# Graph attention on one Trainium2 core: the product of attention weights and features takes all 128 feature columns instead of one head's 32

## The chip, the cores and the metric

The program runs on one core of a Trainium2 chip. The metric is the device time of one execution in microseconds (us). Most executions of one kernel agree within 0.3%.

## What is computed

`x` has 2048 rows of 128 features, `adj` is a 2048 x 2048 graph. Four blocks follow each other, each adding to `x`:

```python
x = x + L0_gnn(layernorm(x), adj, W, a, gamma, beta)   # graph attention, 4 heads of 32 features
x = x + L0_ffn(layernorm(x), ...)                      # product keys: top-k picks, gathered keys and values, causal attention
x = x + L1_gnn(layernorm(x), adj, H_v)                 # graph softmax over adj * score
x = x + L1_ffn(layernorm(x), ...)                      # 32 experts, one for each row
```

The change is in the first one:

```python
h = (x @ W).reshape(n, 4, 32)
e = leaky_relu(src[:, :, None] + dst.T[None, :, :], 0.2)     # src, dst: h times the halves of a
attn = softmax(where(adj[:, None, :] > 0, e, -9e15), axis=-1)
out = einsum('nhm,mhd->nhd', attn, h)                        # head h uses columns 32h to 32h+31 of its row
```

## The kernel before

The 2048 rows are 16 tiles of 128. All engines run hand-written streams that meet in semaphores, and `plan_steps` (line 23) lays down one order of items for all of them: `graph` (the four graph heads of one tile in a row, for tiles 0 and 1), `step` (one of four steps of a tile), `own` and `end`. A step holds up to three strands of different tiles: one graph head `m`, the picks of top keys `p` (almost all of it on VectorE, DVE in the profile), and two heads of causal attention of tile `q`. There are 64 graph heads (16 tiles by 4). The first eight run in `graph`, the others one to a step; the last is done at about 2496 us. `tail_tensor` then does the last two blocks.

Between these strands stand `fetch` calls (line 679). GpSimd (POOL) gathers rows of a table from DRAM into `ring`, four slots of four gathers each, and `sum_pair` on TensorE weights and sums two slots (L668) and so frees them. GpSimd waits for TensorE when all four slots are full, TensorE waits for the gathers when they are empty.

A graph head goes like this. TensorE writes masked logits into `wide` (`show_head`, L742 and L743, bf16); ScalarE (ACT) bends them (L941); DVE adds and takes the row maximum (L1145); ACT takes the exponential (L947). Then comes `sum_head` on TensorE, which calls `turn_and_sum`: 16 blocks of 128 x 128 weights are transposed, four at a time, into one of two PSUM buffers `turn` (L687), ACT copies each four to `pt_sb` (L892), and TensorE multiplies each block, as stationary operand, with the features of the same 128 neighbours, as moving operand, and sums all 16 in PSUM `acc` (L696). An f32 transpose is one record in the trace and an f32 product is two, so that one head shows 16 records of L687 and 32 of L696. DVE waits for the sum in `graph_head_out` (L1156), scales the 32 columns into `g_out`, and goes on with its own stream; behind it in a step stands `pick_pairs`, the second half of the picks. `sum_head` of the next head waits for that read already (`after(pe, gat_out, m)`).

The same `turn_and_sum` serves the causal attention (L803, "values_of") and the last graph block in the tail (L343), with 128 columns of moving operand in both.

Of the kernel before, what the change touches and what calls it, by code (L numbers as in the profile page):

```python
# [12 lines left out]
P = 128  # L13
# [72 lines left out]
def build_network(nc, x, adj, W, WT, a, gamma, beta, WqpkT, pkT, Wq, kv_table, Wo, Hv,  # L86
# [3 lines left out]
    GH, GD = 4, 32  # L90
# [32 lines left out]
    with ExitStack() as ctx:  # L123
# [3 lines left out]
        def sem(name):  # L127
            return ctx.enter_context(nc.semaphore(name))

        def after(eng, s, n):  # L130
            if n > 0:
                eng.wait_ge(s, n)
# [5 lines left out]
        h_all = last3[:, 0:N]  # L138
# [121 lines left out]
        acc = ctx.enter_context(nc.psum_tensor("acc", [P, 512], F32))  # L260
# [6 lines left out]
        dst_shown, dst_used, gat_bent, gat_logit, gat_exp, gat_turned, gat_copied, gat_summed, gat_out = [  # L267
            sem("gat_" + n) for n in "shown used bent logit exp turned copied summed out".split()]
# [354 lines left out]
        def _(pe):  # L623
# [59 lines left out]
            def turn_and_sum(probs, widths, turned, copied, count, rhs, dst):  # L683
                def turns(q):
                    for b in range(widths[q]):
                        col = (4 * q + b) * P
                        mm = pe.transpose(turn[q % 2][:, b * P:(b + 1) * P], probs[:, col:col + P], ident[:, :])  # L687
                    mm.then_inc(turned, 1)

                turns(0)  # L690
                for q in range(len(widths)):
                    if q + 1 < len(widths):
                        turns(q + 1)
                    pe.wait_ge(copied, count + q + 1)
                    for b in range(widths[q]):
                        mm = pe.matmul(dst, pt_sb[:, q % 2, b * P:(b + 1) * P], rhs(4 * q + b),  # L696
                                       start=(q + b == 0), stop=(q == len(widths) - 1 and b == widths[q] - 1))
                return mm
# [47 lines left out]
            def sum_head(m, probs):  # L746
                s = m % STEPS
                pe.wait_ge(gat_exp, m + 1)
                after(pe, gat_out, m)
                turn_and_sum(probs, [4] * CH, gat_turned, gat_copied, m * CH,  # L750
                             lambda b: h_all[:, b * P + s * GD:b * P + (s + 1) * GD],
                             acc[:, 2 * P + s * GD:2 * P + (s + 1) * GD]).then_inc(gat_summed, 1)

            def graph(it):

                first = STEPS * it["g"]
                kept = it["kept"]
                for s in range(STEPS):
                    after(pe, dst_used, first + s)
                    show_head(first + s)  # L760
                    if s == 1:
                        fetch(it["fetch"][0])
                for s in range(STEPS):
                    turn_groups(it["turn"].get(s + 1, []))
                    kept += len(it["turn"].get(s + 1, []))
                    fetch(it["fetch"][s + 1])
                    after(pe, rows_out, kept)
                    sum_head(first + s, fast_dst[s])

            def step(it):  # L770
# [46 lines left out]
                if m is not None:  # L817
                    sum_head(m, masked_dst)
# [585 lines left out]
```

## Time and profile before

| | |
|---|---|
| median of 3 runs | 3371.64 us (3368.63 to 3379.38) |
| profiled execution, its time | 3383.6 us |
| its span (first to last instruction) | 3381.9 us |
| mean granted clock of TensorE | 0.77 of full speed |
| busy: PE, PEld, DVE, ACT, POOL | 2282.8, 1574.5, 1777.8, 1042.1, 1985.9 us |

PE is TensorE's matmul, PEld its weight load, which overlaps it. [...] No engine is busy throughout: the engines hand work to each other, and what counts in a stretch is who waits last.

### The profile page before, as it was taken

How to read it: one execution, taken by the hardware profiler on the slowest of the kernel's cores; microseconds unless marked ns; L12 is line 12 of the kernel's file. 1: busy time of each engine (PE TensorE's matmuls, PEld its weight loads, DVE VectorE, ACT ScalarE, POOL GpSimd, SP SyncE). 2: the span in 40 equal slices, each digit the busy share in tenths (PEclk: the TensorE clock that was granted, in tenths of full speed). 3: DMA queues.
4: the chain of work that ended last, by engine and by line, in shares of the span. 5: the costliest groups of instructions: out<-in, count | busy, mean ns of one | idle time of the engine just before them, and what ended most of it. 6: DMA issues, size and time to landing. Idle time of an engine off the chain costs nothing.

```text
span 3381.9 us, 42188 instructions
## 1 busy us (share of the span) xinstructions
PE 2282.8 (68%) x14066; PEld 1574.5 (47%) x14066; DVE 1777.8 (53%) x6185; ACT 1042.1 (31%) x1966; POOL 1985.9 (59%) x2078
## 2 busy tenths in 40 slices
PE   5356674756656676767686768686877676765776
PEld 4234453543434454545454545554544444444555
DVE  3636455362645555556565656565565555126543
ACT  3132232322223232424242433343432222222323
POOL 0054665747566677777777776767667777750000
PEclk7566665676666787879787988898888788887888
DMA  2023433424333344443434343434333434332110
GB/s 56 14 81 88 122 98 93 122 86 124 91 111 107 100 125 132 116 134 114 134 113 138 108 139 101 131 105 117 102 114 111 121 108 121 111 97 96 63 56 19
DMA packets 164632, 348.20 MB, mean 103 GB/s; under 512 B 38816, under 2 KB 91712, under 8 KB 160192
## 3 DMA queue, kind: packets, MB, share of 16 engines
q0 software_dynamic: 98624, 269.62, 27.9%
q1 hardware_dynamic: 65792, 75.90, 7.0%
q8 instruction: 112, 1.84, 0.2%
q14 instruction: 104, 0.85, 0.1%
HBM read 333.83 MB, written 11.53 MB: 102 GB/s over the span
## 4 chain that ended last, share of the span: by engine, by line
PE 33%; POOL 23%; DVE 20%; issue 11%; ACT 8%; DVEq 2%; DMA 2%; SPq 0%; ACTq 0%; POOLq 0%
POOL ring L617 23%; PE acc L696 12%; PE turn L687 6%; PE wide L799 3%; DVE kv L1145 3%; ACT att_p L941 2%; DMA ring<-in_kv_table,idxT 2%; PE rowsum L668 2%; PE wide L742 2%; PE wide L743 2%; ACT pt_sb L892 1%; DVE att_m L1173 1%; DVE pos L1216 1%; DVE sims L1208 1%; DVE pos L1210 1%
## 5 line engine op out<-in xcount | busy, mean ns | idle before, releaser
L617 POOL DMA_INDIRECT ring<-in_kv_table,idxT x2048 | 1975.3, 964 | 1036.5 <-issue 601.6
L696 PE MATMUL acc<-kv,pt_sb 128*128 128x32 f32 (+1 forms) x3968 | 639.8, 317 | 97.2 <-ACT pt_sb L892 96.9
L696 PEld LDWEIGHTS acc<-kv,pt_sb 128*128 128x128 f32 x3968 | 602.3, 234 | 146.5 <-ACT pt_sb L892 146.5
L668 PE MATMUL rowsum<-ring,w_block 128*32 128x256 f32 x4096 | 355.1, 458 | 297.6 <-DMA ring<-in_kv_table,idxT 292.8
L892 ACT ACTIVATE pt_sb<-turn 128x512 f32<-128x512 f32 (+2 forms) x608 | 328.2, 562 | 439.4 <-PE turn L687 438.5
L799 PE MATMUL wide<-kv,qT 128*128 128x512 f32 (+3 forms) x576 | 305.4, 671 | 159.6 <-DVE gs L1145 119.1
L668 PEld LDWEIGHTS rowsum<-ring,w_block 128*32 128x32 f32 x4096 | 108.3, 120 | 500.0 <-DMA ring<-in_kv_table,idxT 338.1
L687 PE MATMUL turn<-ident,kv 128*128 128x128 f32 x1280 | 236.8, 330 | 71.0 <-ACT kv L906 27.0
L799 PEld LDWEIGHTS wide<-kv,qT 128*128 128x128 f32 x576 | 124.5, 235 | 306.3 <-issue 306.3
L1173 DVE TENSOR_REDUCE att_m<-wide 128x1 f32<-128x128 f32 (+14 forms) x120 | 147.0, 1225 | 216.9 <-PE wide L799 211.8
L1145 DVE CUSTOM_DVE_ANT_0 kv<-wide,att_p 128x2048 f32<-128x2048 f32 x56 | 128.3, 2292 | 220.1 <-ACT att_p L941 220.1
L687 PE MATMUL turn<-ident,att_p 128*128 128x128 f32 x960 | 165.7, 309 | 112.0 <-ACT kv L906 98.7
L687 PEld LDWEIGHTS turn<-ident,kv 128*128 128x128 f32 x1280 | 190.3, 181 | 104.6 <-issue 74.7
L326 POOL DMA_DIRECT2D out<-ring x4 | 3.1, 772 | 352.9 <-DVE ring L489 352.9
L687 PEld LDWEIGHTS turn<-ident,att_p 128*128 128x128 f32 x960 | 126.3, 159 | 145.6 <-ACT kv L906 114.4
L947 ACT ACTIVATE kv<-kv,gs 128x2048 f32<-128x2048 f32 x64 | 128.0, 2000 | 126.7 <-DVE gs L1148 126.7
L1003 ACT ACTIVATE top_e<-top_d 128x32 f32<-128x32 f32 x64 | 14.7, 229 | 472.3 <-DVE top_d L1218 472.3
L899 ACT ACTIVATE sums_sb<-rowsum 128x256 f32<-128x256 f32 x128 | 48.9, 382 | 313.6 <-PE rowsum L668 313.6
L742 PE MATMUL wide<-kv,identb 128*128 128x512 bf16 x256 | 122.2, 477 | 26.5 <-DVE gs L1145 22.1
L994 ACT ACTIVATE att_p<-wide,att_nm 128x128 f32<-128x128 f32 (+14 forms) x120 | 133.6, 1113 | 14.7 <-DVE att_nm L1175 14.4
L1128 DVE TENSOR_TENSOR w_block<-wT,row_head 128x128 f32<-128x128 f32 x128 | 36.9, 289 | 166.1 <-PE rowsum L668 163.7
L1156 DVE TENSOR_SCALAR g_out<-acc,gs 128x32 f32<-128x32 f32 x64 | 16.1, 251 | 202.9 <-PE acc L696 201.1
(228 smaller groups left out, 3286.7 us busy)
## 6 DMA issues: line engine op xcount, KB each, us to landing
kv<-in_adj SPq DMA_DIRECT2D x32, 1024.0 KB, 5.0
ring<-in_kv_table,idxT POOLq DMA_INDIRECT x2048
wq_pair<-in_Wq SPq DMA_DIRECT2D x64, 128.0 KB
v_dram<-sums_sb SPq DMA_DIRECT2D x128, 64.0 KB
kv<-v_dram SPq DMA_DIRECT2D x16, 512.0 KB, 4.1
att_p<-in_Wo SPq DMA_DIRECT2D x16, 512.0 KB, 5.6
xt<-in_x SPq DMA_DIRECT2D x16, 64.0 KB
x_dram<-x SPq DMA_DIRECT2D x16, 64.0 KB
```

Of the source, the lines that this page charges most:

```text
L617: pool.indirect_dma_start(ring[:, slot, i, :], None, kv_table, bass.IndirectOffsetOnAxis(idxT[:, r % 3, u:u + 1], 0))\
L668: mm = pe.matmul(rowsum[32 * k:32 * k + 32, 0:ROW], w_block[:, at:at + 32], ring[:, slot, k, :], start=(tk == 0), stop=(tk == 3))
L687: mm = pe.transpose(turn[q % 2][:, b * P:(b + 1) * P], probs[:, col:col + P], ident[:, :])
L696: mm = pe.matmul(dst, pt_sb[:, q % 2, b * P:(b + 1) * P], rhs(4 * q + b), start=(q + b == 0), stop=(q == len(widths) - 1 and b == widths[q ...
L742: pe.matmul(wide[:, cols], identb[:, :], edge_hide[:, cols], start=True, stop=False)
L743: mm = pe.matmul(wide[:, cols], sel_head[:, m % STEPS, :], dst3[:, cols], start=False, stop=True)
L799: mm = pe.matmul(wide[:, c * 512:c * 512 + w * P], qT[:, h, :], kv[:, 4 * c:4 * c + w, h * P:(h + 1) * P], start=True, stop=True)
L892: act.activation(pt_sb[:, q % 2, 0:w * P], turn[q % 2][:, 0:w * P], ACT.Copy).then_inc(copied, 1)
L947: act.activation(probs, probs, ACT.Exp, bias=gs[:, s, 1:2], scale=SLOPE, accum_out=gs[:, s, 2:3]).then_inc(gat_exp, 1)
L994: act.activation(att_p[:, 0:q * P], wide[:, 0:q * P], ACT.Exp, bias=att_nm[:, h:h + 1], accum_out=att_sum[:, h:h + 1]).then_inc(p_made, 1)
L1145: dve.tensor_tensor_reduce(probs, wide[:, 0:N], bent, 1.0, -3e38, ALU.add, ALU.max, gs[:, s, 0:1]).then_inc(dst_used, 1)
L1173: dve.reduce_max(att_m[:, h:h + 1], wide[:, 0:q * P], AX)
```

## The change

In `sum_head` the moving operand becomes the whole feature block of the 128 neighbours instead of the head's 32 columns, and the result is 128 columns of `acc` instead of the head's 32. The other 96 columns hold products of this head's weights with the other heads' features, and nothing reads them: DVE still reads `acc[:, 2P + 32s : 2P + 32s + 32]`. The number of instructions, their order on all engines, the semaphores and the DMAs stay as they are; the moving size of 1024 products (2048 records of L696) changes from 128 x 32 to 128 x 128.

```diff
--- before.py
+++ after.py
@@ -748,8 +748,7 @@
                 pe.wait_ge(gat_exp, m + 1)
                 after(pe, gat_out, m)
                 turn_and_sum(probs, [4] * CH, gat_turned, gat_copied, m * CH,
-                             lambda b: h_all[:, b * P + s * GD:b * P + (s + 1) * GD],
-                             acc[:, 2 * P + s * GD:2 * P + (s + 1) * GD]).then_inc(gat_summed, 1)
+                             lambda b: h_all[:, b * P:(b + 1) * P], acc[:, 2 * P:3 * P]).then_inc(gat_summed, 1)
```

## Rows read from the trace of the kernel before

**Rows 1.** The page: busy time by engine, and clock in 40 slices of the span.

```profile
PE 2282.8 (68%) x14066; PEld 1574.5 (47%) x14066; DVE 1777.8 (53%) x6185; ACT 1042.1 (31%) x1966; POOL 1985.9 (59%) x2078
...
PEclk7566665676666787879787988898888788887888
```

**Rows 2.** The page: the chain that ended last, by engine and by line.

```profile
PE 33%; POOL 23%; DVE 20%; issue 11%; ACT 8%; DVEq 2%; DMA 2%; SPq 0%; ACTq 0%; POOLq 0%
POOL ring L617 23%; PE acc L696 12%; PE turn L687 6%; PE wide L799 3%; DVE kv L1145 3%; ACT att_p L941 2%; DMA ring<-in_kv_table,idxT 2%; PE rowsum L668 2%; PE wide L742 2%; PE wide L743 2%; ACT pt_sb L892 1%; DVE att_m L1173 1%; DVE pos L1216 1%; DVE sims L1208 1%; DVE pos L1210 1%
```

**Rows 3.** Line 696, all its records; durations are ns, least/median/most.

```profile
L696 PE MATMUL acc<-kv,pt_sb x3968: 195/276/582, 70.3 to 3002.5; 128*128 128x32 f32 x107, 128*128 128x128 f32 x92
L696 PE MATMUL acc<-xn1T,pt_sb x256: 274/275/582, 3077.8 to 3325.3; 128*128 128x128 f32 x128
```

**Rows 4.** Timeline of PE, tile 0's heads: start us, length us, work, idle before.

```profile
67.59 1.91 PE L687 MATMUL turn<-ident,kv 128*128 128x128 f32 x8
...
73.01 1.93 PE L696 MATMUL acc<-kv,pt_sb 128*128 128x32 f32 x16
...
85.65 1.94 PE L687 MATMUL turn<-ident,kv 128*128 128x128 f32 x8 [0.44 <-DVE g_out L1156]
...
92.49 3.46 PE L696 MATMUL acc<-kv,pt_sb 128*128 128x32 f32 x16
```

**Rows 5.** Stretches: us, then busy us (records) by engine, PEclk, DMA share, GB/s.

```profile
66.00:76.00 10.00, 8.73 (x59) 7.22 (x58) 2.84 (x6) 4.14 (x5) 0.00 (x0) 0.81 0.00 0
76.00:86.00 10.00, 9.31 (x46) 8.97 (x45) 0.32 (x2) 4.26 (x6) 0.00 (x0) 0.53 0.00 0
86.00:106.70 20.70, 20.25 (x96) 19.54 (x94) 0.32 (x2) 6.76 (x10) 0.00 (x0) 0.50 0.00 1
...
3092.00:3100.00 8.00, 7.17 (x47) 6.93 (x48) 5.30 (x8) 3.69 (x7) 0.00 (x0) 0.79 0.00 1
3100.00:3108.00 8.00, 6.20 (x51) 5.58 (x50) 1.27 (x6) 3.39 (x6) 0.00 (x0) 1.00 0.01 2
```

**Rows 6.** Timeline of PE in the tail, the same routine with 128 columns.

```profile
3084.62 1.09 PE L687 MATMUL turn<-ident,kv 128*128 128x128 f32 x8 [0.82 <-ACT kv L381]
...
3088.73 2.01 PE L696 MATMUL rowsum<-xn1T,pt_sb 128*128 128x128 f32 x16
3092.58 1.09 PE L687 MATMUL turn<-ident,kv 128*128 128x128 f32 x8 [1.84 <-ACT kv L381]
3093.92 1.97 PE L696 MATMUL acc<-xn1T,pt_sb 128*128 128x128 f32 x8 [0.25 <-ACT pt_sb L892]
...
3098.32 2.01 PE L696 MATMUL acc<-xn1T,pt_sb 128*128 128x128 f32 x16
```

**Rows 7.** DVE's idle before L1156, three stretches: 0:273, 273:1044.3, 1044.3:2550 (us, times).

```profile
  PE acc L696: 64.4, 8
...
  PE acc L696: 110.4, 20
...
  PE acc L696: 26.2, 13
```

**Rows 8.** Timelines of PE and DVE in two steps, around 510 and 727 us.

```profile
509.96 1.74 PE L687 MATMUL turn<-ident,kv 128*128 128x128 f32 x8 [1.03 <-ACT kv L947]
...
516.60 3.46 PE L696 MATMUL acc<-kv,pt_sb 128*128 128x32 f32 x16
...
520.10 0.25 DVE L1156 TENSOR_SCALAR g_out<-acc,gs 128x32 f32<-128x32 f32 x1 [5.39 <-PE acc L696]
...
728.63 0.25 DVE L1156 TENSOR_SCALAR g_out<-acc,gs 128x32 f32<-128x32 f32 x1 [0.87 <-PE acc L696]
```

**Rows 9.** Stretches of one tile each, tile 2 and tile 5; columns as before.

```profile
640.40:834.60 194.20, 120.64 (x700) 81.77 (x699) 96.53 (x363) 53.67 (x111) 121.32 (x128) 0.67 0.36 104
...
1206.20:1370.40 164.20, 112.17 (x733) 76.98 (x732) 96.97 (x358) 53.08 (x112) 125.21 (x129) 0.79 0.43 124
```

**Rows 10.** Waits from 273.1 to 1044.3: who for whom, us, times, longest.

```profile
POOL ring L617 <- PE rowsum L668: 153.4, 25, 24.4
```

## The prediction

> **What bounds the kernel now.** I read the page first: no engine is busy throughout, TensorE is at 68%, and its clock is low in the first third of the span (5 to 7 tenths) and high behind it (8 and 9) [rows 1]. The chain that ended last lies on TensorE for 33% and on GpSimd for 23%; line 696, the one that the change widens, has 12%, and line 687 before it 6% [rows 2]. So TensorE's time counts in places, and the question is where. The graph heads end in DVE's wait at L1156, and that wait, stretch by stretch, is the best map. In the first 273 us DVE waits there for all 8 heads, 64.4 us. From 273.1 to 1044.3 us, tiles 0 to 3, it waits for all 20 heads, 110.4 us. In the remaining 36 heads it waits 13 times, 26.2 us [rows 7]. The graph heads set the pace early, and hardly at all later.
>
> Why a head takes so long early is seen in the timeline. Tile 0's first head runs from 67.59 to 74.94 us, with its last 16 records in 1.93 us, 0.12 us each. Its third runs from 85.65 to 95.95 us (92.49 and 3.46), 10.30 us, with 16 records in 3.46 us, 0.22 us each [rows 4]. [...] There is no gap to blame: what the engine did before and while its clock was low was a dense stream of loads and products of 32 columns.
>
> The tail holds the counterpart, the same routine with 128 columns. Its head from 3092.58 us starts at the half clock behind an idle 1.84 us (8 records in 1.97 us), and rises within itself: its last 16 take 2.01 us, 0.126 each. It ends at 3100.33, after 7.75 us [rows 6]. PEclk is 0.79 there and 1.00 in the next stretch, where PE is busy for only 6.20 of 8 us [rows 5]. The head before it, at full clock, takes 6.12 us (3084.62 to 3090.74) [rows 6]. Fewer busy us, more columns, and the higher clock: I read from this that narrow products don't hold the clock, and wide ones do.
>
> [...]
>
> **The change part by part.** No instruction, wait, DMA or place in a queue changes. Three things do.
>
> *The products themselves.* Sixteen narrow records at full clock take 1.93 us [rows 4], sixteen wide ones 2.01 [rows 6]. The 0.08 us is the length of the last alone: the shortest narrow record is 195 ns, the shortest wide one 274 [rows 3]. [...] So 0 for 2048 records, and 0.08 us for the last one of each head that DVE waits for: 8 + 20 + 13 = 41 heads [rows 7], +3.3 us. At half clock it would be twice that for each.
>
> [...]
>
> *The clock in the two `graph` items, before 273 us.* Eight heads. DVE's 64.4 us over 8 [rows 7] are a mean of 8 us a head, and the timeline has five heads that run at half clock (tile 0's second to fourth, tile 1's third and fourth), the other three at full. These heads follow each other with 0.44 us of idle between [rows 4], so that a clock once high should stay, as it does in the tail. Each then takes 6.12 instead of 10.30 us, 4.18 less, and nothing else is there to hide it: DVE, ACT and, in tile 0, GpSimd wait. 5 x 4.18 = -20.9 us. The bounds are 5 x 2.55 (10.30 against 7.75, a head that has to raise the clock itself) = 12.8 and 20.9; I take the upper one because the first head in each item is at full clock already.
>
> *The clock in the steps.* In the 20 heads from 273.1 to 1044.3 us the timeline shows 15 whole heads at half clock and 5 at full, and one more at half behind them, so 16. The one at 509.96 us is typical: 10.10 us to the end of its last record at 520.06, and DVE waits 5.39 us for it. The step at 727 us, at full clock, shows what remains: 0.87 us [rows 8]. Removing a wait of 5.39 down to 0.87 allows 4.5 us a head, so that the saving isn't cut off by DVE's own work. In a step the products follow a pause (1.03 us here, longer ones before it) at half clock, so I price them by the tail's head that raises the clock itself: 10.10 - 7.75 = 2.35 us; full clock from the start would be 10.10 - 6.12 = 3.98. What follows a head in the step also runs a little faster if the clock is still up. I take 2.5, near the lower end: 16 x 2.5 = -40.0 us, with 37.6 and 63.7 as bounds.
>
> GpSimd could take this back, as its gathers have their own pace. Tile 5, where DVE waits little, takes 164.20 us with 125.21 us of GpSimd work; tile 2 takes 194.20 with 121.32 [rows 9]. A tile has 30 us of room before it comes down to the later ones' pace, and three or four heads need 10. From 273.1 to 1044.3 us GpSimd waits 153.4 us for TensorE to free slots [rows 10]: earlier sums release it earlier, and the saving passes through.
>
> *Later tiles* are at 8 and 9 tenths already [rows 1], and of their 26.2 us of waits I give nothing back, 0; at most 13 heads x 2 = 26.
>
> The sum: +3.3 - 20.9 - 40.0 = -57.6 us. Against the profiled execution's own 3383.6 us that is 3326. The median of the runs, 3371.64, lies 12 us under the profiled one, so 3314 us.
>
> **The rivals.** (a) *The clock doesn't follow the columns.* Then only the longer last record is left, 0.08 to 0.16 us for 41 heads: +3.3 to +6.6, 3375 to 3378, no change that can be told. A measurement of this kernel tells about 0.3%, 10 us, from no change. For it speaks that I infer the rule from a few stretches; against it that the narrow stream at 98% busy sits at 0.50 and the wide one at 78% at 1.00. Chance 6%.
>
> (b) *The gathers take the steps' part back.* The waits of TensorE for rows grow by what the heads save, in each tile's end, where both sides have been near the gathers' pace. Then 20.9 and perhaps a third of the 40 remain: -31, 3341. For it: tile 5's 164 us looks like a floor. Against: 153.4 us of GpSimd waiting for TensorE. Chance 15%.
>
> (c) *More than I think*: the clock is up from the start of each head in the steps, and the attention products behind gain too. 3.3 - 20.9 - 63.7 - 13 (half of the later 26) = -94, 3277. Chance 7%.
>
> (d) *Slower: load and stream do not overlap in these products.* If a wide record in this place cost the 80 ns that a single one is longer [rows 3] every time, a head would grow by 32 x 0.08 = 2.6 us; over the 28 heads that always wait (8 + 20) that is 72 us. With the clock's gain of 61 left in, 3371.6 + 11 = 3383; without it 3444. It decides from 61 / (28 x 32) = 68 ns a record. Against it: the wide records of the same line, at 2.01 us for 16. Chance 4%. [...]
>
> **How the numbers follow.** The forecast case, -35 to -80 us, has 68%, (b) 15, (c) 7, (a) 6, (d) 4. Its own range is 3292 to 3337. To leave out no more than 2 in 10 I reach to (b)'s 3345 above and to 3288 below. Faster by over 0.3% (below 3361) are the forecast, (b) and (c): 0.90. (a) gives 0.06 to the same, (d) 0.04 to slower.
>
> **What the changed profile would show.** Right: L696 shows wide records alone, its median for them near 275 ns; tile 0's second to fourth head take some 6 us each, with 16 records in about 2.0 us; PEclk from 76 to 100 us is 1.00; DVE's idle before L1156 is down from 64.4 to about 44 us in the first part and from 110.4 to about 70 in the next; mean clock over the span 0.79 to 0.82; tiles from the fifth on keep their 162 to 165 us. Wrong: PEclk stays 0.50 there (a); the waits at L1156 shrink but TensorE's waits for rows grow as much (b); 16 records take over 3 us at full clock (d). The prediction fails above all if a step's head ends before the clock has risen, so that only the five heads of the `graph` items gain.

## The result, and the profile after

| | before | changed |
|---|---|---|
| median | 3375.51 us (4 runs, 3368.63 to 3386.74) | 3323.19 us (4 runs, 3319.37 to 3327.75) |
| profiled execution, time and span | 3383.6, 3381.9 us | 3321.05, 3319.3 us |
| mean granted clock | 0.77 | 0.80 |

The ratio is 0.9842, with a 95% interval of 0.981 to 0.9875: 1.6% faster, 52 us by the medians. The two profiled executions lie 62.6 us apart, and what follows reads these two.

The page of the changed kernel, to be held against [rows 1, 2]: busy time, PEclk (the clock granted to TensorE, here in tenths of full speed) in 40 slices, and the chain by engine and line.

```profile
PE 2182.5 (66%) x14008; PEld 1501.3 (45%) x14066; DVE 1778.7 (54%) x6185; ACT 1042.6 (31%) x1966; POOL 1984.6 (60%) x2078
...
PEclk8577777677767787979788988788988888877888
...
PE 29%; POOL 27%; DVE 19%; issue 12%; ACT 7%; DVEq 2%; DMA 2%; SPq 0%; ACTq 0%; POOLq 0%
POOL ring L617 27%; PE acc L696 9%; PE turn L687 5%; PE wide L798 4%; DVE kv L1144 3%; ACT att_p L940 2%; DMA ring<-in_kv_table,idxT 2%; PE wide L743 2%; PE rowsum L668 2%; ACT pt_sb L891 2%; DVE att_m L1172 1%; PE wide L742 1%; DVE pos L1215 1%; DVE sims L1207 1%; PE turn L370 1%
```

TensorE does four times the columns in its graph products and is busy for 100 us less: 2182.5 against 2282.8 us. Most of the slices of 5 and 6 tenths in the first third have become 7. Line 696 has gone from 12% of the chain to 9%, GpSimd's gathers from 23% to 27%. (The lines behind 751 have moved up by one: L1156 of before is L1155.)

Timeline of PE, tile 0's heads in the changed kernel; start us, length us, work, idle before.

```profile
69.42 1.16 PE L696 MATMUL acc<-kv,pt_sb 128*128 128x128 f32 x8 [0.84 <-ACT pt_sb L891]
...
72.18 2.01 PE L696 MATMUL acc<-kv,pt_sb 128*128 128x128 f32 x16
...
81.53 1.09 PE L687 MATMUL turn<-ident,kv 128*128 128x128 f32 x8 [0.82 <-ACT kv L946]
...
85.63 2.01 PE L696 MATMUL acc<-kv,pt_sb 128*128 128x128 f32 x16
```

The third head runs from 81.53 to 87.64 us, 6.11 us for 10.30 [rows 4], and its last 16 records take 2.01 us for 3.46. It no longer starts when DVE has read the sum before it (0.44 us of idle), but when ACT has finished its exponential (0.82 us): a second wait has come up from behind the first.

The stretches around it; us, busy us (records) of PE, PEld, DVE, ACT, POOL, PEclk, DMA share, GB/s. PEclk is a share of full speed here; full clock is 1.00 below, and half clock 0.50.

```profile
76.00:86.00 10.00, 8.93 (x76) 8.50 (x77) 0.41 (x2) 5.39 (x9) 0.00 (x0) 1.00 0.01 2
86.00:95.00 9.00, 7.50 (x63) 6.88 (x61) 0.80 (x4) 4.69 (x7) 0.00 (x0) 1.00 0.00 0
```

PE is busy for 83% of the second stretch and has 1.00, where the narrow stream was busy for 98% and had 0.50 [rows 5].

Three stretches of the kernel before and then of the changed one: up to the first step's query product, from there to tile 4's, and the rest; same columns.

```profile
0.00:273.10 273.10, 136.91 (x649) 98.47 (x650) 114.38 (x454) 64.86 (x86) 58.50 (x80) 0.62 0.19 54
273.10:1044.30 771.20, 484.22 (x2719) 331.10 (x2718) 385.72 (x1460) 209.25 (x420) 486.21 (x504) 0.64 0.36 105
1044.30:3381.90 2337.60, 1661.66 (x10702) 1144.95 (x10700) 1277.65 (x4271) 767.98 (x1460) 1441.15 (x1494) 0.83 0.37 108
```

```profile
0.00:251.70 251.70, 112.82 (x646) 77.58 (x650) 114.60 (x454) 64.48 (x86) 59.15 (x80) 0.71 0.20 58
251.70:981.80 730.10, 422.84 (x2699) 287.03 (x2718) 386.36 (x1460) 209.70 (x420) 483.54 (x502) 0.72 0.38 111
981.80:3319.30 2337.50, 1646.88 (x10667) 1136.72 (x10700) 1277.75 (x4271) 768.46 (x1460) 1441.90 (x1496) 0.83 0.37 108
```

This is where the time came from: -21.4 us, -41.1 us and -0.1 us. DVE's idle before the read of the sum in the same three stretches of the changed kernel (us, times; the last one up to 2480 us), against 64.4, 110.4 and 26.2 us [rows 7]:

```profile
  PE acc L696: 43.6, 8
...
  PE acc L696: 71.4, 20
...
  PE acc L696: 20.0, 12
```

A step of the changed kernel, the head before 479 us in the timelines of PE and DVE, to be held against [rows 8]:

```profile
471.81 1.94 PE L687 MATMUL turn<-ident,kv 128*128 128x128 f32 x8 [1.03 <-ACT kv L946]
473.58 1.79 PE L696 MATMUL acc<-kv,pt_sb 128*128 128x128 f32 x8
475.21 0.60 PE L687 MATMUL turn<-ident,kv 128*128 128x128 f32 x4
...
479.02 0.25 DVE L1155 TENSOR_SCALAR g_out<-acc,gs 128x32 f32<-128x32 f32 x1 [2.48 <-PE acc L696]
```

The head starts at half clock (eight transposes in 1.94 us, 0.24 each; PEclk 0.50 from 471.81 to 473.60), reaches full clock within its first products (four transposes in 0.60; PEclk 1.00 from 475.21 to 478.99) and ends at 478.99, after 7.18 us for 10.10. DVE waits 2.48 us for 5.39.

### The profile page after: what moved, and what is told of

It is laid out like the page before. It is cut to its first block, busy times and chain, and to the rows that moved or that the text cites. A ratio compares the mean times of both kernels' runs of the same rounds, so it can differ in the third digit from the quotient of the medians.

```text
span 3319.3 us, 42130 instructions
## 1 busy us (share of the span) xinstructions
PE 2182.5 (66%) x14008; PEld 1501.3 (45%) x14066; DVE 1778.7 (54%) x6185; ACT 1042.6 (31%) x1966; POOL 1984.6 (60%) x2078
## 4 chain that ended last, share of the span: by engine, by line
PE 29%; POOL 27%; DVE 19%; issue 12%; ACT 7%; DVEq 2%; DMA 2%; SPq 0%; ACTq 0%; POOLq 0%
POOL ring L617 27%; PE acc L696 9%; PE turn L687 5%; PE wide L798 4%; DVE kv L1144 3%; ACT att_p L940 2%; DMA ring<-in_kv_table,idxT 2%; PE wide L743 2%; PE rowsum L668 2%; ACT pt_sb L891 2%; DVE att_m L1172 1%; PE wide L742 1%; DVE pos L1215 1%; DVE sims L1207 1%; PE turn L370 1%
## 5 line engine op out<-in xcount | busy, mean ns | idle before, releaser
L696 PE MATMUL acc<-kv,pt_sb 128*128 128x128 f32 x3968 | 599.9, 305 | 108.2 <-ACT pt_sb L891 107.9
L696 PEld LDWEIGHTS acc<-kv,pt_sb 128*128 128x128 f32 x3968 | 543.7, 214 | 157.1 <-ACT pt_sb L891 157.1
L668 PE MATMUL rowsum<-ring,w_block 128*32 128x256 f32 x4096 | 345.7, 445 | 315.1 <-DMA ring<-in_kv_table,idxT 310.1
L798 PE MATMUL wide<-kv,qT 128*128 128x512 f32 (+3 forms) x576 | 288.4, 639 | 153.6 <-DVE gs L1144 113.1
L687 PE MATMUL turn<-ident,kv 128*128 128x128 f32 x1280 | 215.1, 309 | 67.1 <-ACT kv L381 24.5
L687 PEld LDWEIGHTS turn<-ident,kv 128*128 128x128 f32 x1280 | 171.8, 161 | 101.1 <-issue 69.6
L743 PE MATMUL wide<-kv,sel_head 96*128 96x512 bf16 x256 | 116.9, 457 | 12.0 <-ACT xn1T L1022 3.9
L940 ACT ACTIVATE att_p<-wide,src 128x2048 f32<-128x2048 f32 x56 | 109.9, 1962 | 15.2 <-PE wide L743 15.2
```

Of the source, the lines that this page charges most:

```text
L668: mm = pe.matmul(rowsum[32 * k:32 * k + 32, 0:ROW], w_block[:, at:at + 32], ring[:, slot, k, :], start=(tk == 0), stop=(tk == 3))
L743: mm = pe.matmul(wide[:, cols], sel_head[:, m % STEPS, :], dst3[:, cols], start=False, stop=True)
L798: mm = pe.matmul(wide[:, c * 512:c * 512 + w * P], qT[:, h, :], kv[:, 4 * c:4 * c + w, h * P:(h + 1) * P], start=True, stop=True)
L940: act.activation(bent, wide[:, 0:N], ACT.Relu, bias=src4[:, m // STEPS, m % STEPS:m % STEPS + 1], scale=4.0).then_inc(gat_bent, 1)
```

## The experiments

All are timed against the kernel before. Below, "stretches" are the three of the section above, cut at the same places in the program.

**Which heads carry the gain.** Three kernels widen a part of the heads each. The edit (here for the first eight; the others have `8 <= m < 29` and `m >= 29`):

```diff
                 s = m % STEPS
+                low, high = (0, P) if m < 8 else (s * GD, (s + 1) * GD)
...
-                             lambda b: h_all[:, b * P + s * GD:b * P + (s + 1) * GD],
-                             acc[:, 2 * P + s * GD:2 * P + (s + 1) * GD]).then_inc(gat_summed, 1)
+                             lambda b: h_all[:, b * P + low:b * P + high], acc[:, 2 * P + low:2 * P + high]).then_inc(gat_summed, 1)
```

> Wide products in the first eight heads only (m < 8), narrow ones in the other 56. Theory (the gain is the clock in heads that DVE waits for): tile 0's second to fourth head and tile 1's third and fourth run at full clock as in the changed kernel, DVE's idle at the read of the sum is about 44 us before the first step instead of 64.4, and the time is 20 to 22 us under the kernel before, ratio 0.993 to 0.995. Rival (every widened head gains alike, 53 us over 64 heads): 8 x 0.83 = 7 us, ratio 0.998.

> Wide products in heads 8 to 28 only (the steps of tiles 0 to 3 and the first of tile 4). Theory: the step heads last 6.3 to 8.2 us instead of 10.1, the stretch from the first step to the first step of tile 4 is 35 to 45 us shorter than before, and the part ahead of it is as before; time 32 to 42 us under the kernel before, ratio 0.988 to 0.991. Rival (alike in all heads): 21 x 0.83 = 17 us, ratio 0.995. Rival (the clock that the graph items leave behind is needed for the steps): under 20 us.

> Wide products in heads 29 to 63 only. Theory: DVE waits there in few heads, 26.2 us less what it would wait anyway, and tiles keep their 162 to 175 us: ratio 0.998 to 1.001, at most 5 us. Rival (alike in all heads): 35 x 0.83 = 29 us, ratio 0.991. Rival (wide products cost something late, where nothing is gained, and the early part carries more than the total): ratio over 1.001.

Measured: 0.9905 (0.9883 to 0.9926) for the first, 3349.35 us; 0.9891 (0.987 to 0.9912) for the second, 3345.77 us; 0.9979 (0.9963 to 0.9995) for the third, 3375.15 us; the kernel before, timed beside them, had 3382.08 us. The stretches of the first of them, heads 0 to 7 wide:

```profile
0.00:253.90 253.90, 116.41 (x649) 78.19 (x650) 114.59 (x454) 64.58 (x86) 59.51 (x80) 0.70 0.20 58
253.90:1015.70 761.80, 480.63 (x2719) 324.93 (x2718) 386.09 (x1460) 209.18 (x420) 488.16 (x504) 0.65 0.37 107
```

and of the second, heads 8 to 28 wide:

```profile
0.00:274.10 274.10, 137.90 (x648) 99.55 (x649) 114.52 (x454) 64.88 (x86) 58.51 (x80) 0.63 0.19 54
274.10:1007.50 733.40, 429.21 (x2719) 287.84 (x2718) 386.03 (x1460) 209.67 (x420) 482.94 (x502) 0.72 0.38 111
```

Each gain lies where its heads are: 19.2 us before the first step with the first eight wide and none there with the others (253.90 and 274.10 for 273.10 us); 37.8 us in the steps of tiles 0 to 3 with those wide. A gain of 0.83 us a head, alike in all, is out: the 35 late heads would have given 29 us and gave 7. The first kernel gained more than expected, 32.7 us by the medians for 20 to 22, and its profile has 9.4 us of that in the steps, whose products are narrow there as before (761.80 for 771.20 us). The timelines of the steps show where. Two narrow heads, 19 and 24, ran at half clock in the kernel before and at full clock here, 5.92 us each for 10.30 (PEclk over the first of them 0.50 and 1.00). DVE's read of the first of them, in the kernel before and then in this one:

```profile
688.96 0.25 DVE L1156 TENSOR_SCALAR g_out<-acc,gs 128x32 f32<-128x32 f32 x1 [5.37 <-PE acc L696]
```

```profile
665.66 0.25 DVE L1156 TENSOR_SCALAR g_out<-acc,gs 128x32 f32<-128x32 f32 x1 [0.98 <-PE acc L696]
```

With head 24 (a wait of 0.52 us for 4.92) that is 8.8 of the 9.4 us. It is the clock again, but nothing in the edit touches these heads, and what put their clock up is not shown. The parts together make 2.2%, the whole change 1.6%. Heads 19 and 24 are counted twice in that sum (about 0.3%), because the second kernel widens them; the 0.3 to 0.4% that remain are within what the four intervals leave open.

**Half way: 64 columns.**

```diff
+                low, high = (s // 2) * 2 * GD, (s // 2) * 2 * GD + 2 * GD
```

> All 64 heads take 64 columns (two heads' features) instead of 32 or 128. Theory that the clock follows the columns moved: an in-between width holds a clock that is up but does not raise it in a dense stream. Then tile 0's second to fourth heads, which start behind a head at full clock, take about 6 us as with 128 columns, while step heads that start at half clock stay near 10 us: 13 to 25 us under the kernel before, ratio 0.992 to 0.996. Rival (only whether the products are full width matters): as before, ratio 1.000. Rival (anything wider than a head's 32 is enough): as the changed kernel, ratio 0.984.

Measured: 0.9902 (0.9876 to 0.9927), 3345.03 us, more than the 13 to 25 us expected. Timeline of PE in tile 0 and in a step, and the two stretches around them:

```profile
86.43 1.09 PE L687 MATMUL turn<-ident,kv 128*128 128x128 f32 x8 [0.88 <-ACT kv L947]
...
90.44 1.96 PE L696 MATMUL acc<-kv,pt_sb 128*128 128x64 f32 x16
...
285.13 1.97 PE L687 MATMUL turn<-ident,kv 128*128 128x128 f32 x8 [2.15 <-ACT kv L906]
...
291.98 1.96 PE L696 MATMUL acc<-kv,pt_sb 128*128 128x64 f32 x16
```

```profile
76.00:95.00 19.00, 14.14 (x121) 13.25 (x119) 3.00 (x11) 9.38 (x14) 0.00 (x0) 0.97 0.03 4
...
285.00:294.00 9.00, 8.87 (x52) 8.57 (x56) 3.70 (x22) 2.47 (x5) 4.68 (x5) 0.61 0.31 87
```

Both parts of the expected mechanism are there, though not its size. In tile 0, behind a head at full clock, the last head takes 5.97 us (86.43 to 92.40), as with 128 columns. The step's head starts at half clock and gets to its last sixteen records before the clock is up: 8.81 us (285.13 to 293.94). Of the twenty heads in the steps of tiles 0 to 3, eleven stayed at half clock throughout, at 10.35 to 10.39 us, and three took 8.74 to 8.84; with 128 columns all twenty reached full clock before their last sixteen records. The kernel's time ahead of the first step was 250.7 us, the whole gain of the change there; in the steps of tiles 0 to 3 it took 756.3 us, a gain of 14.9 for 41.1. It is not shown that all of these 14.9 us belong to the width: heads 19 and 24 take 6.46 and 6.67 us here, and they were as fast in the first kernel above with narrow products. DVE's wait for the sums fell by only 7.0 us, from 110.4 to 103.4. Where the rest was gained is open. So in these stretches a clock that was up stayed up with 64 columns, and one that was down seldom rose.

**The clock raised by other work.** The products stay narrow; five products of 128 x 256 whose result nothing reads are put into the steps of heads 8 to 28, three before TensorE waits for DVE, two before the head.

```diff
+            def fill_in(it, count):
+                m = it["g"]
+                if m >= 29:
+                    return
+                after(pe, o_in, it["met"] // 2)
+                after(pe, gat_out, m)
+                after(pe, x2_made, len(owned))
+                for _ in range(count):
+                    pe.matmul(acc[:, 0:2 * P], ident[:, :], mix_keys[:, 0:2 * P], start=True, stop=True)
...
                 if m is not None:
+                    fill_in(it, 3)
                     pe.wait_ge(dst_used, m + 1)
...
                 if m is not None:
+                    fill_in(it, 2)
                     sum_head(m, masked_dst)
```

> Products stay narrow; in the steps of heads 8 to 28 TensorE does five more f32 products of 128 x 256 that nothing reads (three before it waits for DVE, two before the head's first transpose; 0.43 us each at full clock, 0.85 at half). Theory (it is the clock, whoever raises it): the heads start at full clock and take 5.6 us where it holds, more where the narrow products let it fall on the way: lengths of 5.6 to 8 us for 9.9, DVE waits less at the read of the sum, 15 to 40 us under the kernel before, ratio 0.988 to 0.996. Rival (the wide product itself is what is faster, by whatever way): the heads stay at 9.9 us and the fill costs up to 21 x 1.7 us (the two behind the wait) = +36 us, ratio 1.003 to 1.011.

Measured: 0.9878 (0.985 to 0.9906), 3342.65 us. Timeline of PE in one of its steps, and its stretch:

```profile
495.90 1.09 PE L687 MATMUL turn<-ident,kv 128*128 128x128 f32 x8
...
499.90 1.93 PE L696 MATMUL acc<-kv,pt_sb 128*128 128x32 f32 x16
```

```profile
491.00:502.00 11.00, 9.82 (x83) 8.07 (x79) 8.94 (x42) 5.60 (x11) 8.56 (x9) 1.00 0.33 94
```

With its narrow products the head takes 5.93 us (495.90 to 501.83) where it took 10.1, at a PEclk of 1.00 for 0.51. Three of the five products take 1.56 us ahead of it and two 1.13, so that a further one costs 0.43 us. Of the twenty heads in the steps of tiles 0 to 3 one stayed at half clock (10.27 us); DVE's wait for the sums fell from 110.4 to 70.1 us and the steps took 733.3 us for 771.2, where wide products in the same heads had given 733.4. This settles the mechanism: adding work to TensorE, and leaving the graph's own products as they were, gives 36 us. The wide product is not faster in itself; what counts here is TensorE's clock, and in this step the fill took it from 0.51 to 1.00.

The narrow products do not always pull the clock down within one head, as this one shows. In tile 0 of the kernel before it took little more than that. Its first head has full clock in its products (PEclk 1.00 from 70.34 to 74.94), and the second loses it at its start (1.00 from 75.37 to 76.50, 0.50 from 76.69 to 78.50); timeline of PE in the kernel before:

```profile
75.37 1.06 PE L687 MATMUL turn<-ident,kv 128*128 128x128 f32 x8 [0.44 <-DVE g_out L1156]
76.69 1.92 PE L696 MATMUL acc<-kv,pt_sb 128*128 128x32 f32 x8 [0.25 <-ACT pt_sb L892]
```

Eight transposes still take 1.06 us, and the eight records behind them 1.92, where the first head's took 1.08.

**Both, and variations.** The same fill in the changed kernel; then eight products for five (`fill_in(it, 5)` and `fill_in(it, 3)`).

> The changed kernel plus the same five unread products in the steps of heads 8 to 28. Theory: the heads of the steps, 6.3 to 8.2 us in the changed kernel because each has to raise the clock itself, start at full clock and take 5.8 to 6.3; 17 heads x 1.2 = 20 us, less up to 15 us for fill that lies on the path; 0 to 20 us under the changed kernel, ratio to before 0.978 to 0.985. Rival (the gathers bind now in tiles 0 to 3): the same time as the changed kernel however short the heads get, GpSimd's waits for TensorE shrink and TensorE's waits for rows grow by as much.

> As the one before with eight unread products (five before the wait for DVE, three before the head). Theory: the clock is up either way, and the further three products cost 0.4 to 0.9 us each where they are not hidden, one of them behind the wait: 5 to 20 us over the version with five. Rival (five were too few to raise the clock in most steps): heads shorter than there and the time lower by up to 15 us.

Measured: 0.9805 (0.9779 to 0.9831), 3314.69 us, with five, and 0.9855 (0.9829 to 0.988), 3333.91 us, with eight. Five come out 8.5 us below the changed kernel's 3323.19, but the two were not timed side by side, and the intervals of their ratios, 0.9805 and 0.9842, overlap: a gain over the changed kernel is not shown. Eight, timed beside the five, cost 19 us more. The steps of tiles 0 to 3 took 728.0 us with five and 740.7 with eight, for 730.1 in the changed kernel. DVE waited there for the sums for 70.0 us with five and 79.1 with eight, although the heads are as short: with eight the fill stands in the way of the sum.

Then three of the changed kernel with fill from head 12 on: five products as before; four, all of them before the wait for DVE; and these four up to head 43.

```diff
-                if m >= 29:
+                if not 12 <= m < 29:
```

> Wide products, the five unread products only in heads 12 to 28, not in tile 0's steps, where the filled version took 158.4 us against 155.0 in the changed kernel. Theory: tile 0 is back at 155 us, the rest as in the filled version: 3 us under it, ratio to before 0.978 to 0.981. Rival (the difference in tile 0 is chance): the same as the filled version.

> Wide products, four unread products in heads 12 to 28, all before TensorE waits for DVE, none behind it. Theory (the clock that they raise lasts over the pause of 1 to 3 us to the head, and nothing of them is on the path): heads of 5.8 to 6.5 us and up to 10 us under the version with five, ratio 0.976 to 0.980. Rival (the clock falls again in the pause): heads of 6.3 to 8 us as in the changed kernel, ratio 0.982 to 0.986.

> As the one before, in heads 12 to 43. Theory (the gathers pace tiles 4 to 7 at about 162 us, and DVE waits for few heads there): within 5 us of it. Rival (the heads of these tiles that still run at half clock count): up to 15 us less, from the 18 to 20 us that DVE waits there.

Measured: 0.9785 (0.9764 to 0.9807), 3310.99 us; 0.98 (0.9777 to 0.9824), 3315.14 us; 0.9785 (0.9763 to 0.9807), 3309.34 us. All three beat the kernel before, the first and the last by 2.1%; among themselves and against the five from head 8 they can't be told apart. In the first, tile 0 was indeed back: DVE's read of head 12's sum comes 152.6 us behind the start of the first step, as in the changed kernel (152.3), for 155.8 with the fill in tile 0. In the second, 15 of the 16 filled heads up to tile 3's last took at most 6.17 us, so the clock did last over the pause, but nothing came of having no fill behind the wait. The third was 5.8 us under the second by the medians, which the intervals don't tell from nothing.

**When columns begin to cost.**

```diff
-                             lambda b: h_all[:, b * P:(b + 1) * P], acc[:, 2 * P:3 * P]).then_inc(gat_summed, 1)
+                             lambda b: last3[:, b * P:(b + 2) * P], acc[:, 2 * P:4 * P]).then_inc(gat_summed, 1)
```

> Each product takes 256 columns (this block's features and the next block's) into 256 columns of the sum; only the head's 32 are read. [...] The 28 heads that DVE waits for cost 3.2 us each more: 70 to 110 us over the changed kernel, ratio to before 1.005 to 1.02. Rival (the columns cost in proportion already below 128, and the clock's gain hid it): the same rise per 128 columns as from 32 to 128 would be 0.01 us a record, so a head of 6.0 us and no more than 6 us over the changed kernel.

Measured: 1.0161 (1.0135 to 1.0187), 3435.96 us, 113 us over the changed kernel's by the medians and 108 by the ratios; I had given 70 to 110. Timeline of PE in tile 0, and its stretch:

```profile
87.46 1.06 PE L687 MATMUL turn<-ident,kv 128*128 128x128 f32 x8 [0.44 <-DVE g_out L1155]
...
93.20 3.62 PE L696 MATMUL acc<-kv,pt_sb 128*128 128x256 f32 x16
```

```profile
76.00:98.00 22.00, 20.19 (x109) 16.78 (x108) 0.96 (x6) 8.60 (x13) 0.00 (x0) 1.00 0.00 1
```

Sixteen records now take 3.62 us at full clock, where 32 and 128 columns take 1.93 and 2.01. A head takes 9.36 us (87.46 to 96.82), nearly the 10.30 us of the narrow one at half clock. So 128 columns cost 0.08 us more than 32 in sixteen records, and 256 cost 1.69 us more; where between 128 and 256 the cost begins was not measured. The parts of that sum were not as I had them: I had put all of it into the 28 heads that DVE waits for, and against the changed kernel's profile, 122.0 us in all, the first two stretches have 25.7 and 50.3 us of it (277.4 and 780.4 us), the later tiles the other 46.0 (2383.5). The 3.2 us a head of that forecast rest on what I took to pace a record, which no run shows; the head above took 3.25 us more than the changed kernel's (9.36 for 6.11).

## Why the prediction was right, point by point

**The reading of the clock** was right: the narrow stream loses it although it is dense, the wide one keeps it. A clock that follows how busy TensorE is, read as time in instructions, does not fit: 0.50 at 98% busy (20.25 of 20.70 us, 32 columns) [rows 5] and 1.00 at 83% (7.50 of 9.00 us, 128 columns) in the changed kernel. The filled kernel's 1.00 is in a stretch that is 89% busy and decides nothing between this reading and that of the columns. That it is the columns, and nothing else that comes with them, rests on four widths (32, 64, 128, 256) of one product. Rival (a) is out by the same rows.

**The clock in the `graph` items**, -20.9 us: measured -21.4 to the first step, DVE's wait 43.6 us where I had said about 44, the third head 6.11 us for 6.12. Head by head it is a little less: the five at half clock went from 50.6 to 31.6 us, 19.0, and the other three grew by 0.4. The missing 1.9 us are almost all in two heads. Tile 0's second had its first transposes at full clock already (see above), so there was 3.75 to save and not 4.18; tile 1's third starts at half clock behind 2.53 us of idle and takes 7.15 us, so that a clock once high did not stay there. The stretch gained more than its heads, and 0.93 us of that lies ahead of the first of them (it starts at 66.66 for 67.59 us), where the edit can't act. The premise that the first head of each item is at full clock already holds in tile 0 for its products alone: its first eight transposes take 1.91 us [rows 4].

**The clock in the steps**, -40.0 us: measured -41.1, DVE's wait 71.4 for about 70. Pricing them by a tail head that starts at half clock was the right choice over one at full clock; the row at 471.81 us shows such a head. The count and the price were both a little off and met by luck: 15 heads and not 16 lie in this stretch (the sixteenth is tile 4's), they went from a mean of 10.30 to 7.54 us (6.56 to 8.45), 2.76 each for 2.5, and the five that had full clock before cost 1.6 us together. The filled kernel, whose heads mostly start at full clock, took 728.0 us for 730.1, but its fill takes time of its own just ahead of the head, so it doesn't show what a clock that is up for nothing would bring. The two measured stretches are net of the longer products, which the forecast has as a term of its own, below.

**The products themselves**, +3.3 us: mis-sized, small. The wide head is longer by more than its last record. From its first product to DVE's read it takes 4.80 us at full clock (69.42 to 74.22) and the narrow one took 4.63 (70.34 to 74.97), 0.17 us a head where I had 0.08; over 40 heads that DVE waits for it is 6.8 us. The timelines of the two heads show why: each of the three groups of products takes 0.07 to 0.08 us longer until what follows it starts, not the last alone, and the transposes between them give 0.03 back twice. What paces a record, on which the forecast's 0 for all the others rested, no run shows. What the runs show is that sixteen at full clock take 1.93, 1.96, 2.01 and 3.62 us with 32, 64, 128 and 256 columns, and their sixteen weight loads 1.92, 1.92, 1.92 and 3.32 us.

```profile
70.34 1.08 PE L696 MATMUL acc<-kv,pt_sb 128*128 128x32 f32 x8 [0.84 <-ACT pt_sb L892]
...
74.97 0.25 DVE L1156 TENSOR_SCALAR g_out<-acc,gs 128x32 f32<-128x32 f32 x1 [2.52 <-PE acc L696]
```

```profile
74.22 0.25 DVE L1155 TENSOR_SCALAR g_out<-acc,gs 128x32 f32<-128x32 f32 x1 [2.70 <-PE acc L696]
```

The first two lines are the kernel before, PE and DVE; the last is DVE in the changed one.

Rival (d), in which every record would be 80 ns longer, is out: 16 wide records take 2.01 us in the graph heads too, for 1.93 with 32 columns, which is 5 ns a record against the 68 at which (d) turns slower. And TensorE was busy for 100 us less, not more.

**Later tiles**, 0: the third stretch is 2337.50 us for 2337.60. In the timed runs of the late heads alone there were 7 us where I had expected at most 5, a ratio of 0.9979 with an interval that ends at 0.9995: a little is gained there. Rival (c) asked for 13 us here and for full clock from the start of each step head, and neither came.

**The gathers taking the gain back**, rival (b): a little of it is there. Waits from the first step to tile 4; who for whom, us, times, longest. The first line is the kernel before, the others the changed one.

```profile
PE rowsum L668 <- DMA ring<-in_kv_table,idxT: 77.8, 27, 4.7
```

```profile
POOL ring L617 <- PE rowsum L668: 104.4, 19, 21.2
...
PE rowsum L668 <- DMA ring<-in_kv_table,idxT: 90.0, 30, 5.0
```

GpSimd's wait for TensorE fell by 49 us, from 153.4 [rows 10], so that the cover was real and bore the gain; TensorE's wait for rows grew by 12 us. That the filled kernel took hardly more from these stretches is not the gathers' doing: with five products GpSimd's wait is 104.8 us and TensorE's 87.8, near the changed kernel's 104.4 and 90.0, and DVE's wait for the sums is 70.0 for 71.4. The heads are shorter, but the last two unread products stand right before them (1.10 us in one step), which fits that nothing is left of it.

**The scale.** From -57.6 us the forecast was 3314; measured 3323. The profiled pair gives -62.6 and the medians -52, because the profiled execution of the kernel before was one of its slower ones. The mechanism's size was right to within this spread; the parts, as said, erred in both directions by a few us.

## What to carry to other kernels

When TensorE's clock is low in a dense stretch, look at how many columns its products move, not only at its gaps: here sixteen f32 records at full clock took 2.01 us with 128 columns and 1.93 with 32, and tile 0's later heads had a granted clock of 1.00 for 0.50. Count only the stretches in which another engine waits for the result; here the first 29 of 64 heads made nearly all of the gain. Fill with work that nobody reads raised the clock as well (1.00 for 0.51 over one step's head): five products gave 36 us with narrow products. On top of wide ones their gain is not shown, and eight cost 19 us against five.

## What was not expected of the hardware

Raising and holding the clock were different things here: with 64 columns the granted clock was 0.97 over tile 0's later heads, while eleven of twenty step heads, which had started at half clock, stayed at 10.4 us. Narrow products at full clock kept it for a whole head of 5.9 us, and in tile 0 lost it at the start of the second. The same narrow head ran at either clock from one kernel to the next though nothing in its own step is changed: 10.30 and 5.92 us for heads 19 and 24. And one change of width moved the owner of a wait: at full clock tile 0's third and fourth heads waited for ACT's exponential (0.82 us), no longer for DVE.
